# Wider selections and a second bank pair in the first attention's opening, and the up product of the gated layers as three fp32r products

## The diff under test

The up product's weights and features are each split into a high part (rounded to fp32r) and a low part (the rest, also fp32r), and the product is high·high + low·high + high·low: six fp32r matmuls for a half of a column tile in place of two f32 ones. ScalarE copies the weights' high part piece by piece during the local attention, GpSimd subtracts for the low part, ScalarE and VectorE make the two parts of the features. The feed-forward banks are taken in the other order. In the first attention, selections 8 to 15 contract over all 128 rows with a matrix that is zero outside the 32 wanted rows, the value product is split in two with selections between the parts, and the first units of scores alternate between banks 0/1 and 2/3.

```diff
+        select_in_all = sb("select_in_all", [P, P // 32, 4, P], F32R)
+        w1_high = sb("w1_high", [P, KD, 2 * HID], F32R)
...
+        def score_bank(g, pair, it):
+            return 2 if g == 0 and pair * NT + it in (1, 3, 5) else 0
... GpSimd, behind the local attention's diagonals
+                    for piece in range(4):
+                        k, c = piece // 2, slice((piece % 2) * HID, (piece % 2 + 1) * HID)
+                        e.wait_ge(s_w1h, at(i, s_w1h, 4 * l + piece + 1))
+                        e.tensor_tensor(w1_low[:, k, c], w1[:, k, c], w1_high[:, k, c].bitcast(F32),
+                                        ALU.subtract).then_inc(s_w1l, 1)
+                    e.wait_ge(s_t2, at(i, s_t2, (l + 1) * H2))
+                    fill(shifted_x[:, :, 0:1], zero_one[:, 0:1]).then_inc(s_zx, 1)
... ScalarE: before the loop, in the opening, in the local attention, before the up product
+            for a in range(P // 32):
+                e.activation(select_in_all[:, a, :, :], setup_select, ACT.Copy, scale=0.0).then_inc(s_pad, 1)
+            e.wait_ge(s_pad, P // 32)
+            for a in range(P // 32):
+                rows = slice(32 * a, 32 * a + 32)
+                e.activation(select_in_all[rows, a, :, :], setup_select[rows, :, :], ACT.Copy).then_inc(s_padc, 1)
...
-                for m in (0, 2, 4, 6, 8, 9, 10, 11, 12, 13, 14, 15):
+                copy_v1(0)
+                stack_pair(0)
+                stack_pair(2)
+                copy_v1(1)
+                for m in (4, 6, 8, 9, 10, 11, 12, 13, 14, 15):
                     stack_pair(m)
...
                         exps2(pair, 1)
+                        if pair == 0:
+                            e.wait_ge(s_lw[2], at(i, s_lw[2], 16 * (l + 1)))
+                        k, c = pair // 2, slice((pair % 2) * HID, (pair % 2 + 1) * HID)
+                        e.activation(w1_high[:, k, c], w1[:, k, c], ACT.Copy).then_inc(s_w1h, 1)
...
-                    e.activation(hT[:, 0, :], bank[2][:, :], ACT.Copy).then_inc(s_nTc, 1)
-                    e.activation(hT[:, 1, 1:T], bank[3][:, 0:T - 1], ACT.Copy).then_inc(s_nTc, 1)
+                    e.activation(plain_x[:, 0, :], bank[2][:, :], ACT.Copy).then_inc(s_nTc, 1)
+                    e.activation(shifted_x[:, 0, 1:T], bank[3][:, 0:T - 1], ACT.Copy).then_inc(s_nTc, 1)
... VectorE: maxima of the opening, low part of the features ahead of the variance
-                        e.tensor_tensor_reduce(masked1[:, a, 0:w], bank[a][:, 0:w], ...
+                        e.tensor_tensor_reduce(masked1[:, 2 * (it % 2) + a, 0:w], bank[score_bank(g, pair, it) + a][:, 0:w], ...
...
+                    for k, f in enumerate((plain_x[:, :, :], shifted_x[:, :, 1:T])):
+                        e.wait_ge(s_nTc, at(i, s_nTc, KD * l + k + 1))
+                        e.tensor_tensor(f[:, 1, :], bank[2 + k][:, 0:T - k], f[:, 0, :].bitcast(F32),
+                                        ALU.subtract).then_inc(s_nlo, 1)
                     e.wait_ge(s_dshift, at(i, s_dshift, l + 1))
... TensorE: selections, scores, value product, up product
+                    if m < 8:
                         (as before, 32 rows)
+                    else:
+                        e.matmul(b[:, :], select_in_all[:, pair % 4, 2 * n, :], high1[:, j, :], start=True, stop=False)
+                        e.matmul(b[:, :], select_in_all[:, pair % 4, 2 * n + 1, :], low1[:, j, :], start=False,
+                                 stop=True).then_inc(s_sel, 1)
...
+                    to = score_bank(g, pair, it)
+                    last = n - 2 if n <= 6 else n - 1
                     for a in range(2):
-                        if n:
-                            e.wait_ge(s_m1, at(i, s_m1, 2 * (n - 1) + a + 1))
+                        if last >= 0:
+                            e.wait_ge(s_m1, at(i, s_m1, 2 * last + a + 1))
...
+                for n in range(2):
+                    for t in (2 * n, 2 * n + 1):
+                        (value product of token tile t, as before)
+                    ins.then_inc(s_v, 1)
+                    for m in range(4 * n, 4 * n + 4):
+                        stack_pair(m)
...
+                    e.wait_ge(s_zx, at(i, s_zx, l + 1))
+                    e.wait_ge(s_w1l, at(i, s_w1l, 4 * (l + 1)))
                     for m in range(HT):
                         r = P if m < HT - 1 else HREST
                         for half, done in ((1, s_g), (0, s_a)):
-                            b = bank[(3, 2)[half] + 2 * (m % 2)]
+                            b = bank[(5, 4)[half] - 2 * (m % 2)]
                             if m >= 2:
                                 e.wait_ge(s_ar, at(i, s_ar, l * HT + m - 1))
-                            for k in range(KD):
-                                ins = e.matmul(b[0:r, :], w1[:, k, half * HID + m * P:half * HID + m * P + r], hT[:, k, :],
-                                               start=(k == 0), stop=(k == KD - 1))
+                            for n, (w, part_x) in enumerate(((w1_high, 0), (w1_low, 0), (w1_high, 1))):
+                                if m == 0 and half and part_x:
+                                    e.wait_ge(s_nlo, at(i, s_nlo, KD * (l + 1)))
+                                for k in range(KD):
+                                    ins = e.matmul(b[0:r, :], w[:, k, half * HID + m * P:half * HID + m * P + r],
+                                                   (plain_x, shifted_x)[k][:, part_x, :],
+                                                   start=(n == 0 and k == 0), stop=(n == 2 and k == KD - 1))
                             ins.then_inc(done, 1)
```

More of the change, by code:

```diff
@@ L106, in adaln_block @@
         mv = sb("mv", [P, 5, 2])
-        wait_word = sb("wait_word", [P, 1])
+        wait_word = sb("wait_word", [P, 2])
         zero_one = sb("zero_one", [P, 2])
@@ L126, in adaln_block @@
                                             for n in range(4))
+        plain_x, shifted_x = (stack[:, 2 * n * T:2 * (n + 1) * T].rearrange("p (s q) -> p s q", s=2) for n in range(2))
+        w1_low = stack[:, 18 * T:18 * T + KD * 2 * HID].rearrange("p (k n) -> p k n", k=KD)
         masked2 = stack[:, 16 * T:18 * T].rearrange("p (n c) -> p n c", n=4)
-        scratch = sb("scratch", [P, 26 * T])
+        scratch = sb("scratch", [P, 24 * T])
         def part(a, n, pattern, **kw):
@@ L140, in adaln_block @@
         more_diag = part(18, 2, "p (s q) -> p s q", s=2).bitcast(BF16).rearrange("p s (a q) -> p (s a) q", a=2)
-        masked1 = part(20, 2, "p (s k) -> p s k", s=2)
+        masked1 = part(20, 4, "p (s k) -> p s k", s=4)
         diag1 = [diag[:, n, :] for n in range(G)] + [more_diag[:, n, :] for n in range(G)]
@@ L163, in adaln_block @@
         gain_mean = part(19, 1, "p (l k c) -> p l k c", l=DEPTH, k=KD)
-        w1_other = scratch[:, 20 * T:20 * T + KD * 2 * HID].rearrange("p (k n) -> p k n", k=KD)
+        w1_other = scratch[:, 13 * T:13 * T + KD * 2 * HID].rearrange("p (k n) -> p k n", k=KD)
         w1_dram = nc.dram_tensor("w1_scratch", [DEPTH, P, KD * 2 * HID], F32).ap()
@@ L172, in adaln_block @@
         s_silu_e = sem("silu_exp")
+        s_pad = sem("padded_select_cleared")
+        s_padc = sem("padded_select_ready")
         s_silu_t = sem("silu_transposed")
@@ L247, in adaln_block @@
         s_nT = sem("ffn_stream_transposed", DEPTH)
-        s_nTc = sem("ffn_features_ready", DEPTH * KD)
+        s_nTc = sem("ffn_high_features_ready", DEPTH * KD)
+        s_nlo = sem("ffn_low_features_ready", DEPTH * KD)
+        s_zx = sem("ffn_first_column_zeroed", DEPTH)
+        s_w1h = sem("w1_high_ready", DEPTH * 4)
+        s_w1l = sem("w1_low_ready", DEPTH * 4)
         s_rd = sem("rstd_diagonal_ready", DEPTH)
@@ L506, in _, with copy_v1 @@
                     e.activation(high1[:, j, :], bank[4 + j][:, :], ACT.Copy).then_inc(s_high, 1)
-                for n in range(2):
+                def copy_v1(n):
                     e.wait_ge(s_v, at(i, s_v, n + 1))
@@ L740, in maxima1 @@
                     e.wait_ge(s_s1, at(i, s_s1, 2 * ((g * 2 + pair) * NT + it + 1)))
-                    e.memset(wait_word[:, :], 0.0)
+                    e.memset(wait_word[:, it % 2:it % 2 + 1], 0.0)
                     for a in range(2):
-                        e.tensor_tensor_reduce(masked1[:, a, 0:w], bank[a][:, 0:w], near[:, NEAR[it]:NEAR[it + 1]], -1.0, -NEG,
+                        e.tensor_tensor_reduce(masked1[:, 2 * (it % 2) + a, 0:w], bank[score_bank(g, pair, it) + a][:, 0:w], near[:, NEAR[it]:NEAR[it + 1]], -1.0, -NEG,
                                                ALU.add, ALU.min, neg_max[:, g % 2, 2 * pair + a, it:it + 1]).then_inc(s_m1, 1)
@@ L919, in _ @@
                         e.wait_ge(s_g, at(i, s_g, l * HT + m + 1))
-                        e.tensor_tensor(gate_in[0:r, m % 2, :], bank[2 + 2 * (m % 2)][0:r, :], rstd_all[0:r, :],
+                        e.tensor_tensor(gate_in[0:r, m % 2, :], bank[4 - 2 * (m % 2)][0:r, :], rstd_all[0:r, :],
```

(41 more changed lines are left out.)

## The program it belongs to

```python
# first attention, per batch; heads of 16 features
attn = einsum('bhqd,bhkd->bhqk', q, k) * scale + alibi_and_causal_mask
out  = einsum('bhqk,bhkd->bhqd', softmax(attn), v) @ W_out
...
for l in range(2):                         # feed-forward part of each layer, HID = 682
    x = x + local_attention(...) @ wo[l]
    h = shift_token(x)                     # second half of the features comes from the token before
    h = (h - mu) / sqrt(var + 1e-05) * lg + lb
    h = h @ w1[l] + b1[l]                  # 256 -> 2 * 682
    a, g = split(h, 2)
    x = x + (a * gelu(g)) @ w2[l] + b2[l]
```

## The kernel as it stood

| | before |
|---|---|
| time, median of 3 runs (us) | 2768.65 (2766.57 to 2773.42) |
| profiled execution, its own time (us) | 2755.91 |
| its span in the trace (us) | 2754.1 |
| mean granted TensorE clock | 0.914 |
| TensorE matmul busy | 2400.9 us, 87% |
| VectorE busy | 1543.9 us, 56% |
| ScalarE busy | 940.2 us, 34% |
| GpSimd busy | 650.1 us, 24% |
| up product (line 1305), busy | 341.6 us, 768 records |

### Its profile

The page is one execution under the profiler, slowest core; times in us unless marked ns, Lnnn a source line. Parts: engine busy times, 40 slices in busy tenths (PEclk is TensorE's granted clock), DMA queues, the critical chain, the costliest instruction groups (busy, mean ns, idle before and its releaser), DMA issues.

```text
span 2754.1 us, 38437 instructions
## 1 busy us (share of the span) xinstructions
PE 2400.9 (87%) x12654; PEld 1372.6 (50%) x12654; DVE 1543.9 (56%) x4408; ACT 940.2 (34%) x3380; POOL 650.1 (24%) x542
## 2 busy tenths in 40 slices
PE   4888899798997989979898898988989888997988
PEld 3445454455544555445544555545455454543555
DVE  3556555556555565465744656446665565645565
ACT  0442324424244242432334322333323423244231
POOL 1131213213122131231322322213212222123131
PEclk9799898899988999889989898899998999989999
DMA  4100111001100002001020011100101001110011
GB/s 163 57 13 19 54 37 35 24 8 54 47 24 24 29 34 70 1 24 39 24 70 1 24 39 39 55 1 24 60 17 55 1 31 54 35 36 24 8 54 54
DMA packets 54679, 100.64 MB, mean 37 GB/s; under 512 B 11487, under 2 KB 45233, under 8 KB 52153
## 3 DMA queue, kind: packets, MB, share of 16 engines
q1 hardware_dynamic: 54456, 97.84, 10.4%
HBM read 90.79 MB, written 7.04 MB: 36 GB/s over the span
## 4 chain that ended last, share of the span: by engine, by line
PE 38%; issue 34%; DVE 16%; POOL 8%; ACT 3%; SPq 1%; POOLq 0%; DMA 0%; DVEq 0%; ACTq 0%
PE bank L1305 10%; PE bank L1240 4%; DVE scratch L860 4%; PE bank L1322 3%; PE bank L1210 3%; POOL diag L417 3%; PE bank L1144 3%; PE bank L1253 2%; DVE scratch L826 2%; DVE scratch L824 2%; PE bank L1224 2%; PE bank L1198 2%; POOL rnorm L407 2%; ACT scratch L547 2%; DVE scratch L808 1%
## 5 line engine op out<-in xcount | busy, mean ns | idle before, releaser
L1305 PE MATMUL bank<-hT,w 128*128 128x512 f32 (+1 forms) x768 | 341.6, 599 | 0.0
L417 POOL TENSOR_TENSOR diag<-square,neg_max 128x512 bf16<-128x512 f32 x192 | 195.8, 1041 | 610.4 <-DVE neg_max L850 422.5
L743 DVE CUSTOM_DVE_ANT_0 scratch<-bank,near 128x512 f32<-128x512 f32 (+3 forms) x512 | 229.7, 486 | 194.2 <-issue 194.2
L407 POOL TENSOR_TENSOR rnorm<-ssq,half_power 128x8 f32<-128x8 f32 x128 | 236.9, 1863 | 418.8 <-ACT scratch L547 418.4
L523 ACT ACTIVATE scratch<-bank,key_bias 128x256 f32<-128x256 f32 (+3 forms) x512 | 240.8, 524 | 176.7 <-PE bank L1054 170.1
L860 DVE RECIPROCAL scratch<-bank 128x512 f32<-128x512 f32 (+1 forms) x80 | 217.2, 2715 | 134.3 <-PE bank L1240 134.3
L565 ACT ACTIVATE scratch<-bank 128x512 f32<-128x512 f32 (+1 forms) x256 | 125.3, 541 | 481.1 <-PE bank L1210 481.1
L547 ACT ACTIVATE scratch<-bank 128x64 f32<-128x64 f32 x1024 | 211.7, 264 | 135.6 <-PE bank L1144 80.5
L1144 PE MATMUL bank<-wqkv,hT 128*128 128x512 f32 x512 | 240.0, 629 | 14.9 <-ACT hT L533 14.9
L1305 PEld LDWEIGHTS bank<-hT,w 128*128 128x128 f32 (+1 forms) x768 | 135.4, 180 | 189.6 <-issue 187.1
L547 ACT ACTIVATION_READ_ACCUMULATOR scratch<-bank 128x1 f32 x1024 | 209.1, 249 | 0.0
(11 more groups left out here) (175 smaller groups left out, 4026.4 us busy)
## 6 DMA issues: line engine op xcount, KB each, us to landing
wqkv<-in_L_ffn_wqkv_dram SPq DMA_DIRECT2D x17, 1536.0 KB, 6.5
w<-w_scratch SPq DMA_DIRECT2D x16, 1364.0 KB, 5.9
w<-in_L_ffn_w_dram SPq DMA_DIRECT2D x17, 640.0 KB
wo<-in_L_ffn_wo_dram SPq DMA_DIRECT2D x17, 512.0 KB, 3.8
y<-in_L_attn_x_dram SPq DMA_DIRECT2D x9, 512.0 KB, 4.7
mod_row<-mod_scratch SPq DMA_DIRECT2D x8, 512.0 KB, 4.4
x_res<-in_L_attn_x_dram SPq DMA_DIRECT2D x8, 512.0 KB, 3.7
out_dram<-x_res SPq DMA_DIRECT2D x8, 512.0 KB, 3.3
```

Of the source, the lines that this page charges most:

```text
L407: return e.tensor_tensor(dst, src, half_power[:, 0:width], ALU.pow)
L417: return e.tensor_tensor(dst.rearrange("p (t c) -> p t c", t=NT), square[:, 0:1, :].to_broadcast([P, NT, P]), values.rearrange("p (t o) -> ...
L743: e.tensor_tensor_reduce(masked1[:, a, 0:w], bank[a][:, 0:w], near[:, NEAR[it]:NEAR[it + 1]], -1.0, -NEG, ALU.add, ALU.min, neg_max[:, g % ...
L1305: ins = e.matmul(b[0:r, :], w1[:, k, half * HID + m * P:half * HID + m * P + r], hT[:, k, :], start=(k == 0), stop=(k == KD - 1))
```

## Measured

Faster: a run takes 4.0% less time than it did.

The kernel after takes 2657.36 us (2640.85 to 2668.39), against 2767.85 us: a ratio of 0.9595 (95% interval 0.9567 to 0.9623), 110 us less. The prediction was 2682 us, in a range of 2640 to 2730.

A forecast was written before the change was run, and what follows sets the result against it. TensorE was taken to bound the up product, and waits for VectorE's maxima the opening. Savings of 4 + 2.2 + 4.7 = 10.9 us per batch, 87 us over eight, took 2768.65 to 2682 us, range 2640 to 2730.

The forecast's parts named there:

- The up product in the first layer: First layer's feed-forward: sixty fp32r matmuls replace forty f32 records, VectorE keeps up; 4 us less per batch.
- the forecast bounds of 0.20 and 0.245: Up product: us per 512-column fp32r matmul, 0.20 from the key scores, 0.245 from the down product's records.
- The up product in the second layer: Second layer's feed-forward: VectorE also handles the next batch's statistics, limiting the gain to 2.2 us per batch.
- VectorE's start of the tiles: Second layer's up product: VectorE starts tiles at 723.44, so the down product cannot go much earlier than now.
- The parts made in idle time: Up product's high and low parts: the weights' split was to fit idle time of ScalarE and GpSimd.
- The low part of the features: Up product: it adds some 1.4 us to the variance's chain, hidden behind the first tile.
- The opening: First attention's eight units: 15.2 us falls to 10.5 us with two bank pairs, 4.7 us less per batch.
- eight waits for VectorE's maxima: Opening: each of eight units waits for VectorE's maxima of the one before, up to 1.60 us.
- 13,300 columns: Opening's selections and scores: about 11 us at 1.2 GHz, half of that at 2.4.
- the overlap: Opening: with two bank pairs the units overlap; VectorE needs about 8 us for its maxima, 10.5 us expected.
- The strongest way to the other side: Up product: fp32r held at lower clock, 8 us more in each of 16 layers, 2859 us; slower outcome 0.04.
- The forecast of 87 us: Whole kernel: 10.9 us less per batch, 87 us over eight batches, from 2768.65 to 2682 us.

## Afterwards

### Why the prediction was right, and which steps missed

**The up product in the first layer: forecast 4 us a batch less, measured 3.4.** The mechanism was the forecast one: plain f32 takes two records of about 0.43 us for 512 columns, and three fp32r matmuls replace them. Each came every 0.233 us, inside the forecast bounds of 0.20 and 0.245, and the stretch went from 21.76 to 18.37 us. The lower bound was a misreading: the twelve key scores that it was taken from use 64 rows each and start in pairs (two at 703.32, two at 703.54), so their 2304 columns passed two matmuls at a time, and a stream over 128 rows could not be priced from them. The Trainium skill, "FP8 and Floating Point Precision", section "TensorE Precision Notes", says that true FP32 takes four passes through the array; the trace agrees, with 0.87 us for an f32 product against 0.233 for one in fp32r. With the new up product and the old opening the two up stretches fell by 52 us over eight batches, so this half of the gain is the product's own.

**The up product in the second layer: forecast 2.2 us, measured 2.9.** The forecast took 1.8 us less here than in the first layer, because VectorE also prepares the next batch and so holds the down product back. The cause was there and its size was not: in the batches without the lower clock the stretch went from 22.69 to 19.78 us, 2.91 less against 3.40 in the first layer. The missing 0.49 us stands mostly at the eight matmuls for the next batch's features, ahead of the down product: in batch 2 they took 1.24 us in place of 0.93, as VectorE's normalising now ends 0.9 us behind their start, where it had ended ahead of it. VectorE's start of the tiles, which the forecast also used, did not move: at the upper clock it stands 5.3 us behind the first matmul in both kernels. The later start that it read (723.44 in batch 2, 7.0 us behind) came of 3.4 us at the lower clock, which only two of the eight batches had. With a third of the matmuls left out VectorE ran without a stop at 1.86 us a tile, and the first layer gained 27 us over eight batches in place of the 45 that the matmuls alone would give: VectorE is the limit next in line. The two layers together came to 6.3 us a batch against 6.2, and that closeness is luck, as one was forecast 0.6 too high and the other 0.7 too low.

**The parts made in idle time: the weights' as forecast, the features' nearly.** GpSimd is busy 106 us longer and ScalarE 47, and no matmul of the up product waits for either. The low part of the features was to hide behind the first tile. It makes GpSimd's diagonal 0.4 us later, the first tile became shorter too, and so the product that spreads the deviation waits about 0.4 us (0.41 in the second layer of batch 2) in each of the twelve layers without the lower clock. Added to the first layer's 3.4 us, it would make 3.8 of the 4 that were forecast.

**The opening: forecast 4.7 us a batch less, measured 5.7, and this is the mis-sized term.** The stretch of the first scores was put at 10.5 us, between TensorE at the lower clock and at the upper. It took 8.7, all at 2.4 GHz; 0.7 us a batch was given back in the value product and selections ahead of it. The forecast read the old 15.2 us as eight waits for VectorE's maxima, up to 1.60 us each. But 1.60 us is the idle time of a weight load; the matmul at that place stood idle for 1.16 us, no other one of that batch for more than 0.2, and 98.3 of the 121.0 us over eight batches ran at the lower clock. Its 13,300 columns also count the scores of a unit's two heads one after the other, though these start together.

Two causes had to come together. With 128-row selections and one bank pair the stretch stayed at 14.9 us, clock 0.64 in one batch; with two pairs and 32-row selections it took 12.2, clock 0.67; with both 8.7, clock 1.00. The first case stops for VectorE's maxima, 0.61 us and less at a time. The second has no stop over 0.1 us before the fall, starts its matmuls within 0.02 us of the whole change's, and falls to 1.2 GHz all the same. When the stops of the one-pair kernel were filled with repeated 128-row selections, the clock stayed at 1.00 and the stretch fell to 13.3 us. In the order "pair first", the second pair is worth 28 us over eight batches (125.8 to 97.7) and the wide selections 28 more (97.7 to 69.7); in the other order the wide selections come first and bring 6, and the pair 50. The kernel of 125.8 us, which has neither, also has the value product in one piece, and the kernel before took 121.0 with the same opening, so some 5 us of these steps are not certain. The forecast priced the overlap, and counted the clock as unknown; it gave the 128 rows no term, and with two pairs they decide the clock.

The Trainium skill, "TensorE: Matmul & The Clock Gate", section "Why this matters for your kernels", says that a single matmul over 32 rows takes as long as one over 128; the traces agree at the upper clock, 0.49 and 0.39 us against 0.50 and 0.40 for a high and low part. So the wide selections cost no time by themselves. The Trainium skill, "TensorE: Matmul & The Clock Gate", section "A second HAM failure mode: psum-queue depth-cycling", tells of short idle times between groups of matmuls that let the clock swing; the one-pair kernel agrees, with stops of 0.61 us and less and a clock of 0.64. In the two-pair kernel with 32 rows the clock fell with no stop over 0.1 us.

**Not forecast: the stretch behind the opening.** Key scores through output products took 15.4 us less over eight batches, with 31.0 us at the lower clock in place of 75.4: the key scores, 38.9 us of it before, had none after. That goes with the opening: in the four kernels whose opening fell to the lower clock the key scores had 19 to 39 us of it, in the four others 0.9 at most.

**The strongest way to the other side, the fp32r stream held at the lower clock, did not come about:** the first layer's up stretches had none of it, the second layer's 13.7 of 161.8 us.

Main cause of the 110 us, by the two traces: the up product's stretches gave 50.4 us over eight batches, because three fp32r matmuls take 0.70 us where a plain f32 product took 0.87, and the opening with the attention behind it gave 61.3 (first scores 51.3, value product -5.4, attention 15.4), because the second bank pair and the 128-row selections together kept TensorE at 2.4 GHz there and let VectorE set the pace; 12.5 us went back in a local attention that drew more of the lower clock, which no run here ties to the change. The medians differ by 110 and the spans by 100: the profiled execution of the kernel before, 2755.91 us, was 12 us under its median, that of the kernel after 1.5 under. That it drew less of the lower clock there is likely and not shown. The forecast of 87 us fell short by the opening's 1.0 us a batch and the attention's 1.9, which had no term.

### What to carry to other kernels

Where a chain of small matmuls is short of its time, read the granted clock of that stretch before counting waits: here a stream without a stop over 0.1 us still lost it, and giving the selections all 128 rows, at the same duration, kept it, but only once the stops were gone, by the second bank pair or by filling them. A plain f32 product that the matmul stream bounds can be had as three fp32r products for 0.70 us in place of 0.87, as long as the engines beside it make the low parts in idle time; look first at the engine next in line, since VectorE at 1.86 us a tile stood close behind TensorE's 2.8. When a change has two parts, time all four kernels, with neither, either and both: each part looked small or large here by the order in which it was added.

### What the runs showed of the hardware that was not expected

A stream of fp32r matmuls over 32 and 64 rows lost the upper clock (selections of 0.50 us became 0.79 us, with no matmul waiting longer than 0.1 us before), and the same stream at the same pace, with selections over 128 rows, kept it in all eight batches. An fp32r matmul of 512 columns with a fresh weight load came every 0.233 us, for 42 weight columns as for 128 (the last tile of the first layer: 594.76 to 595.69 holds four), against 0.43 for each of the two records of plain f32; so the width of the weight load does not set that pace.
